# Node stage of a graph layer: two PSUM banks per ScalarE and VectorE instruction, and list gathers placed before the last group of scatters

### Which function is being tuned?

```python
# x: 100000 x 128 float32; 25000 edges, dst sorted before the call; edge_attr: 25000 x 50
h = jnp.maximum(_layernorm(x, axis=-1), 0.0)
W = jax.nn.relu(edge_attr @ mlp_w1 + mlp_b1) @ mlp_w2 + mlp_b2
messages = W * h[dst]
agg = jax.ops.segment_sum(messages, src, num_segments=h.shape[0])
h_new = h + agg
return x + (h_new @ lin_w + lin_b)
```

### What does the change do?

Quads are handled in pairs. One relu on ScalarE empties two banks (1024 columns), and one addition on VectorE takes two. The semaphores `turned`, `relu_done`, `lin_done` and `added` count pairs. TensorE transposes two quads in a row, then multiplies two quads in a row. On ScalarE the relu of a pair stands behind the normalisations of two quads. On VectorE the addition of the first pair stands at the end of the batch's step, and that of the second pair in the next batch's step where the addition of the last quad stood. At the end, GpSimd issues the two gathers of the list before the last group of four scatters instead of after it.

```diff
             for q in range(QUADS):
                 t = LAST * BATCH + q * QUAD
-                sp.wait_ge(added[q], NB)
+                sp.wait_ge(added[q // 2], NB)
...
                 pool.wait_ge(rstd_ready, b + 1)
                 if b:
-                    pool.wait_ge(turned[q], b)
+                    pool.wait_ge(turned[q // 2], b)
...
+            def fetch_list():
+                pool.wait_ge(lidx_ready, 1)
+                nc.gpsimd.indirect_dma_start(
+                    lsrc_i[:, :], None, src_rows,
+                    bass.IndirectOffsetOnAxis(ap=lidx[:, :], axis=0)).then_inc(lsrc_gathered, 16)
+                for s in range(RING):
+                    pool.wait_ge(y_stored[s], 16 * ((NG - s + RING - 1) // RING))
+                nc.gpsimd.indirect_dma_start(
+                    ry[:, :], None, y_dram,
+                    bass.IndirectOffsetOnAxis(ap=lidx[:, :], axis=0)).then_inc(ry_gathered, 16)
+
             for g in range(NG):
+                if g == NG - 1:
+                    fetch_list()
                 for k in range(QUAD):
                     scatter(g, k)
-            pool.wait_ge(lidx_ready, 1)
-            nc.gpsimd.indirect_dma_start(
-                lsrc_i[:, :], None, src_rows,
-                bass.IndirectOffsetOnAxis(ap=lidx[:, :], axis=0)).then_inc(lsrc_gathered, 16)
...
...
             def lin(b, q):
-                pe.wait_ge(relu_done[q], b + 1)
-                if q % 2 == 0 and (not isinstance(b, int) or b):
-                    pe.wait_ge(added[q], b)
+                if q % 2 == 0:
+                    pe.wait_ge(relu_done[q // 2], b + 1)
+                    if not isinstance(b, int) or b:
+                        pe.wait_ge(added[q // 2], b)
...
                 if q % 2 == 0:
-                    bias(b, q, False).then_inc(lin_done[q], 1)
+                    bias(b, q, False)
                     bias(b, q + 1, True)
                 else:
-                    last.then_inc(lin_done[q], 1)
+                    last.then_inc(lin_done[q // 2], 1)
...
                 turn(b, 2)
+                turn(b, 3)
                 lin(b, 0)
-                turn(b, 3)
                 lin(b, 1)
                 if more:
                     turn(b + 1, 0)
+                    turn(b + 1, 1)
...
                 lin(b, 2)
-                if more:
-                    turn(b + 1, 1)
                 lin(b, 3)
...
-            def relu_quad(b, q):
-                act.wait_ge(turned[q], b + 1)
-                nc.scalar.activation(hT[:, q, :], ps[:, q, :], ACT.Relu).then_inc(relu_done[q], 1)
+            def relu_pair(b, h):
+                act.wait_ge(turned[h], b + 1)
+                nc.scalar.activation(hT[:, 2 * h:2 * h + 2, :].rearrange("p q c -> p (q c)"),
+                                     ps[:, 2 * h:2 * h + 2, :].rearrange("p q c -> p (q c)"),
+                                     ACT.Relu).then_inc(relu_done[h], 1)
...
                 norm(b, s, 2, lambda: e_root(0, 0, 2 * QUAD) if last else root(b + 1, s1))
-                relu_quad(b, 0)
                 norm(b, s, 3)
-                relu_quad(b, 1)
+                relu_pair(b, 0)
...
                 norm(b + 1, s1, 0)
-                relu_quad(b, 2)
                 norm(b + 1, s1, 1)
-                relu_quad(b, 3)
+                relu_pair(b, 1)
...
-            def add_quad(b, s, q):
-                dve.wait_ge(lin_done[q], b + 1)
-                x_quad = xs[:, s, q * QUAD:(q + 1) * QUAD, :].rearrange("p t f -> p (t f)")
-                nc.vector.tensor_tensor(x_quad, ps[:, QUADS + q, :], x_quad, ALU.add).then_inc(added[q], 1)
+            def add_pair(b, s, h):
+                dve.wait_ge(lin_done[h], b + 1)
+                x_pair = xs[:, s, 2 * h * QUAD:2 * (h + 1) * QUAD, :].rearrange("p t f -> p (t f)")
+                nc.vector.tensor_tensor(x_pair, ps[:, QUADS + 2 * h:QUADS + 2 * h + 2, :].rearrange("p q c -> p (q c)"),
+                                        x_pair, ALU.add).then_inc(added[h], 1)
...
                 steps[5]()
                 if not first:
-                    add_quad(b - 1, (s + XSLOTS - 1) % XSLOTS, 3)
+                    add_pair(b - 1, (s + XSLOTS - 1) % XSLOTS, 1)
                 steps[6]()
                 stats(4)
                 steps[7]()
                 stats(5, 6, 7)
-                add_quad(b, s, 0)
                 stats(8, 9, 10, 11, 12)
-                add_quad(b, s, 1)
                 stats(13, 14, 15)
...
                 next_steps[0]()
                 next_steps[1]()
-                add_quad(b, s, 2)
+                add_pair(b, s, 0)
                 next_steps[2]()
```

More of the change, by code:

```diff
@@ L158, in build @@
         hn_by_act = sem("hn_by_act")
[L159 to L162, removed]
+        turned = [sem(f"turned{h}") for h in range(2)]
+        relu_done = [sem(f"relu_done{h}") for h in range(2)]
+        lin_done = [sem(f"lin_done{h}") for h in range(2)]
+        added = [sem(f"added{h}") for h in range(2)]
         gathered_early = sem("gathered_early")
@@ L240, in store @@
                 b = i * XSLOTS + s
-                sp.wait_ge(added[QUADS - 1], b + 1)
+                sp.wait_ge(added[1], b + 1)
                 sp.dma_start(out_by_part[:, bass.ts(b, BL)],
@@ L438, in turn @@
                     last = nc.tensor.transpose(ps[:, q, k * P:(k + 1) * P], hn[:, q, k, :], ident[:, :])
-                last.then_inc(turned[q], 1)
+                if q % 2:
+                    last.then_inc(turned[q // 2], 1)
             def bias(b, q, opens):
-                if opens and (not isinstance(b, int) or b):
-                    pe.wait_ge(added[q], b)
                 return nc.tensor.matmul(ps[:, QUADS + q, :], ones3[:, :],
@@ L536, in _ @@
             pe.wait_ge(added[0], NB)
-            pe.wait_ge(added[1], NB)
             rows(0, 0)
@@ L543, in _ @@
             e_lin(0, 0)
-            pe.wait_ge(added[2], NB)
-            pe.wait_ge(added[3], NB)
+            pe.wait_ge(added[1], NB)
             rows(1, 1)
@@ L995, in _ @@
             sources(1, 1)
-            add_quad(LAST - 1, (LAST - 1) % XSLOTS, 3)
+            add_pair(LAST - 1, (LAST - 1) % XSLOTS, 1)
             e_bn_group(2)
             steps[3]()
-            add_quad(LAST, LAST % XSLOTS, 0)
             for step in steps[4:]:
                 step()
+            add_pair(LAST, LAST % XSLOTS, 0)
             e_bn_group(3)
-            for q in range(1, QUADS):
-                add_quad(LAST, LAST % XSLOTS, q)
+            add_pair(LAST, LAST % XSLOTS, 1)
             dve.wait_ge(src_ready, 4)
```

### What does the profiler show before the change?

One profiled execution on the slowest core, in us unless ns is written; L12 is line 12 of the kernel. 1 busy time (PEld: TensorE's weight loads), 2 busy tenths in 40 slices (PEclk: granted clock), 3 DMA queues, 4 the chain that ended last, 5 costly groups with the idle time before them and its releaser, 6 DMA issues.

```text
span 749.2 us, 14408 instructions
## 1 busy us (share of the span) xinstructions
PE 557.1 (74%) x3649; PEld 416.3 (56%) x3649; DVE 562.0 (75%) x2566; ACT 480.9 (64%) x1154; POOL 612.1 (82%) x651
## 2 busy tenths in 40 slices
PE   2999999999999999999999999999998100000000
PEld 2878888888888887888555665556665100000000
DVE  7899999999999999999899999999999100000001
ACT  4799999999999999998677777777776000000000
POOL 4788888888888888888388888888888888888883
PEclk9999999999999999999999999999999555555555
DMA  8599999999999998995466766676667444444431
GB/s 319 196 338 347 328 346 330 339 341 346 331 342 339 339 346 326 351 341 200 130 117 122 121 114 113 114 122 120 116 113 124 36 35 36 36 35 36 35 36 14
DMA packets 79306, 147.39 MB, mean 197 GB/s; under 512 B 9623, under 2 KB 60492, under 8 KB 66990
## 3 DMA queue, kind: packets, MB, share of 16 engines
q1 hardware_dynamic: 44574, 121.26, 46.0%
q0 software_dynamic: 34704, 25.85, 24.6%
HBM read 69.67 MB, written 77.40 MB: 196 GB/s over the span
## 4 chain that ended last, share of the span: by engine, by line
PE 50%; DVE 18%; POOL 17%; issue 10%; DMA 2%; DVEq 1%; ACT 1%; SPq 0%; POOLq 0%
PE ps L453 24%; POOL out_dram L390 16%; PE ps L438 15%; DVE eqs L888 8%; PE ps L444 7%; DVE stat L871 3%; PE ps L525 1%; PE ps L509 1%; DVE xs L914 1%; PE ps L466 1%; DMA out_dram<-xdst,sidx 1%; DVE stat L796 1%; ACT hne L642 1%; PE ps L518 1%; DVEq L871 1%
## 5 line engine op out<-in xcount | busy, mean ns | idle before, releaser
L390 POOL DMA_INDIRECT out_dram<-xdst,sidx x196 | 305.7, 1560 | 70.0 <-issue 52.4
L604 ACT ACTIVATE hn<-xs,chain 128x128 f32<-128x128 f32 x539 | 231.8, 486 | 1.2 <-DVE chain L783 1.2
L355 POOL DMA_INDIRECT xdst<-x_dram,dst_i x196 | 191.2, 975 | 33.1 <-issue 33.1
L453 PE MATMUL ps<-lw_sb,hT 128*128 128x128 f32 x1568 | 213.5, 280 | 0.0
L453 PEld LDWEIGHTS ps<-lw_sb,hT 128*128 128x128 f32 x1568 | 192.3, 193 | 4.2 <-issue 1.2
L796 DVE BATCH_NORM_STATS2 stat<-xs 128x6 f32<-128x128 f32 x784 | 177.8, 274 | 1.6 <-DMA xs<-x_dram 1.6
L791 DVE TENSOR_TENSOR xs<-ps,xs 128x512 f32<-128x512 f32 x196 | 134.2, 685 | 12.2 <-PE ps L444 4.5
L438 PE MATMUL ps<-ident,hn 128*128 128x128 f32 x784 | 128.0, 287 | 13.7 <-POOL hn L349 12.7
L349 POOL TENSOR_SCALAR hn<-xs,chain 128x128 f32<-128x128 f32 x245 | 109.7, 451 | 20.3 <-DVE chain L783 12.8
L438 PEld LDWEIGHTS ps<-ident,hn 128*128 128x128 f32 x784 | 86.3, 143 | 63.1 <-issue 53.4
L888 DVE SCALAR_TENSOR_TENSOR eqs<-ps,srcg,before 128x384 bf16<-128x384 f32 x196 | 116.9, 608 | 0.0
(11 more groups left out here) (103 smaller groups left out, 510.5 us busy)
## 6 DMA issues: line engine op xcount, KB each, us to landing
xs<-x_dram SPq DMA_DIRECT2D x48, 1024.0 KB, 7.2
out_dram<-xs SPq DMA_DIRECT2D x48, 1024.0 KB, 5.2
y_dram<-xdst SPq DMA_DIRECT2D x49, 256.0 KB, 2.5
xs<-attr_t_dram SPq DMA_DIRECT2D x49, 100.0 KB
xdst<-x_dram,dst_i POOLq DMA_INDIRECT x196
out_dram<-xdst,sidx POOLq DMA_INDIRECT x196, 3.3
xs<-x_dram SPq DMA_DIRECT2D x2, 512.0 KB, 4.1
out_dram<-xs SPq DMA_DIRECT2D x4, 256.0 KB
```

The source lines that it names most:

```text
L355: nc.gpsimd.indirect_dma_start(xdst[:, t, :], None, x, bass.IndirectOffsetOnAxis(ap=dst_i[:, t:t + 1], axis=0)).then_inc(gathered_early if ...
L390: nc.gpsimd.indirect_dma_start(out, bass.IndirectOffsetOnAxis(ap=sidx[:, t:t + 1], axis=0), xdst[:, t, :], None, compute_op=ALU.add).then_ ...
L453: last = nc.tensor.matmul(ps[:, QUADS + q, k * P:(k + 1) * P], hT[:, q, k * P:(k + 1) * P], lw_sb[:, :], start=(q % 2 == 0 and k == 0), st ...
L604: last = nc.scalar.activation(hn[:, q, k, :], xs[:, s, t, :], ACT.Identity, bias=chain[:, s, 7, t:t + 1], scale=chain[:, s, 6, t:t + 1])
```

### How long did it take before?

| what | value |
| --- | --- |
| median of 3 runs | 752.32 us (751.13 to 752.82) |
| profiled execution: its time, its span | 750.95 us, 749.2 us |
| PE busy | 557.1 us (74%) |
| DVE (VectorE) busy | 562.0 us (75%) |
| ACT (ScalarE) busy | 480.9 us (64%) |
| POOL (GpSimd) busy | 612.1 us (82%) |
| GpSimd gather, L355 | 196 of 975 ns, from 50 to 340 us 28.0 us idle before 167 of them |
| GpSimd normalisation, L349 | 245 of 451 ns, from 50 to 340 us 6.6 us idle before 209 of them |
| GpSimd scatter, L390 | 196 of 1560 ns, started 1.86 us apart |
| stretch 50 to 340 us | PE 100% busy, DVE 98%, ACT 91%, POOL 88% |

### Did it help?

The edit cost 5.0% of the run time.

The changed kernel takes 789.22 us (median of 4 runs, 787.95 to 790.39) against 752.45 us before: ratio 1.0500, 95% interval 1.0478 to 1.0522. It is slower, as forecast, but by 36.8 us and not by 24, and it lies above the range of 764 to 784.

The account below looks back on a forecast made before the run. The prediction took a loop over VectorE, ScalarE and TensorE as the new bound: 7.5 us a batch, 0.55 over GpSimd's 6.96, 26 us over some 47 batches. 752.3 + 26 - 2 = 776 us, range 764 to 784.

Parts of the forecast that it names:

- The main cause: Node stage: a loop through VectorE, ScalarE and TensorE grows past GpSimd's 6.96 us a batch and becomes the bound.
- the size of the loop: Node stage: the loop's terms sum to 7.5 us a batch, 0.55 over 6.96; over some 47 batches 26 us.
- The addition with the chain's end: Loop term on VectorE: addition to the end of shift, plus about 0.53 for 512 more columns, 1.57 us.
- the six normalisations: Loop term: six normalisations before a relu on ScalarE, 2.32 us.
- the handovers: Loop term: four handovers of some 0.03 us, 0.1 us.
- The relu of two banks: Loop term on ScalarE: 0.58 plus about 0.37, 0.95 us.
- the products of two quads with their biases: Loop term on TensorE: both quads of products with the biases between, 0.99 + 0.53 + 1.06, 2.58 us.
- What the wider instructions bring: Node stage: some 0.2 us a batch saved on ScalarE and 0.15 on VectorE, off the path.
- The edge stage moves as a whole: Edge stage: bound by GpSimd's scatters, one every 1.86 us, it moves back by the whole 26 us.
- The end: Kernel's end: the last addition no longer waits for the list gathers' landing and VectorE's small chain, about 2 us less.
- The other side: Node stage rival: more overlap keeps the loop under 6.96 us, only the tail counts, 750 us; chance of faster 0.08.

### Why the forecast of slower was right and its size was not

**The main cause, right.** The forecast said that pairing makes a loop over VectorE, ScalarE and TensorE longer than the 6.96 us of a batch before, which GpSimd's work fills, so that the loop sets the time. It is so: the chain's last two steps stand behind the addition of the second pair on VectorE, the next batch's six normalisations wait for them, the relu of the pair stands behind those six on ScalarE, both quads' products wait for the relu, and the next addition waits for the products. One turn is 7.81 us, a batch took 6.96 before, and the first scatter of the edge stage starts 38.6 us later. With the addition moved behind the chain, and everything else still in pairs, the kernel takes 751.35 us instead of 789.22 and a batch 7.01 us. With it moved two small steps and one tile's statistics earlier it takes 813.14 us and 8.30 us a batch. With VectorE left as changed and the relu put between the normalisations of the two quads (and one quad's transposes behind the products) it takes 764.75 us and 7.29 us a batch, so the order on ScalarE and TensorE counts too; those two moves were not tried apart. With the additions in pairs, the relus in quads and the list gathers moved it takes 751.58 us. The Trainium skill, PSUM — Partial Sum Buffer, section Engine vs sequencer instructions, says that the queues of ScalarE, VectorE and GpSimd are strictly first in, first out. The trace agrees: VectorE idles 0.92 us ahead of the paired addition, while the chain's last steps, which ScalarE is waiting for, and the statistics of twelve tiles stand behind it.

**The step that failed: the size of the loop.** The forecast added the loop up to 7.5 us from five terms; it measured 7.81. The addition with the chain's end (forecast 1.57, measured 1.58) and the six normalisations (2.32, 2.33) were right, and so were the handovers (0.1, 0.12). The relu of two banks was put at 0.95, as one bank's 0.58 and 0.37 for 512 more columns; no row showed that 0.37, and the runs show 0.42 (1003 ns less 579), so it took 1.00. The term that failed is the products of two quads with their biases: 2.58 against 2.78. I took one quad's products to the next bias as 0.99 us and one quad's products as 1.06 us, both from places where TensorE came straight from transposes. In the loop the first quad starts after a wait for the relu and takes 1.09 us to its bias; the biases take 0.53 us as forecast; the second quad starts behind the biases, with the weight load idle 0.42 us beforehand, and takes 1.16 us. The first case stood in the trace of the kernel before, where products that start 0.07 us after their relu take 1.08 us to the bias:

```profile
207.28 1.15 PE L453 MATMUL ps<-lw_sb,hT 128*128 128x128 f32 x8
...
208.36 0.60 PE L444 MATMUL ps<-lb_sel,ones 3*128 3x512 bf16 x2
```

The second case did not stand there, as transposes and no products came right behind biases. Such transposes took 0.66 us in place of 0.60, a hint that what follows a bias takes longer; why it does, no run shows. 0.3 us is 4% of the loop, but what counts is the excess over 6.96: 0.85 us instead of 0.55. Over some 45 batches (38.6 / 0.85; the forecast took 47) the node stage lost 38.6 us where 26 were forecast. These 12.6 us are most of what is missing: 15.3 us between the profiled executions (39.3 against 24), 13.2 us between the forecast of 776 and the median of 789.22. Of the 0.3 us a batch, the products make 0.20, the relu 0.05, and the other terms the rest.

**What the wider instructions bring: off the path, as forecast, but more than forecast.** The forecast put the time saved at some 0.2 us a batch on ScalarE and 0.15 on VectorE and said that it is off the path. A batch has two pairs, and the measured durations save 0.31 us on ScalarE and 0.30 on VectorE. With both in pairs and the second addition moved behind the chain, the kernel takes 751.35 us, no different from before (ratio 0.9988 to 1.002). There GpSimd's four gathers, five normalisations and the short gaps between them fill the 7.01 us of a batch. That they are the bound is read from the trace; no run took work from GpSimd. The Trainium skill, Perfetto Trace Analysis, section Optimizing Scalar/DVE Operations, says that grouping can improve throughput if the engine is saturated. The trace bears out the saving per instruction (1003 ns for twice 579). But VectorE, 98% busy from 50 to 340 us before, is 99% busy in the kernel with the addition moved, although its instructions for a batch had become shorter: there the first step of the chain is recorded with 0.41 us on average, where the changed kernel has 0.19. So a share of 98% did not mean that VectorE set the pace.

**The edge stage moves as a whole, nearly right.** It begins 38.6 us later and its scatters then take 2.3 us more than before, apart from the two gathers. The forecast had it move back by the node stage's loss alone. The cause of these 2.3 us was not isolated; what goes with them is told below.

**The end, right.** For the two list gathers issued before the last four scatters about 2 us less was forecast. With them moved alone, the kernel takes 749.3 us against 751.1, ratio 0.9973 (0.9959 to 0.9987).

**The other side.** The forecast's rival, that the loop stays under 6.96 us by more overlap, did not arise: the terms follow one another with handovers of 0.03 to 0.05 us.

### What carries over to other kernels?

Before you fuse instructions of several engines, write down each loop that closes over one round of the pipeline, in each engine's program order and not by data alone, and add it up: here a wide addition ahead of two small chain steps and one tile's statistics was worth 5% of the kernel. Where a loop has to exceed the bound, what counts is its excess over that bound, so take every term from a row in the same situation (behind a wait, behind another kind of matmul); an error of 4% of the loop was a third of the loss. And fusing on one engine moves the place where the instructions of others may stand: half of the change taken back was worse than the whole (815.71 us with quad additions in their old places under paired relus), while one addition moved behind the chain's last two steps took the whole loss away (751.35 us).

### What did the runs show of the hardware that was not expected?

Pairing the additions on VectorE changed how its loop in the edge stage runs, far from the edit. These are VectorE's waits for nothing that the profile shows, in the changed kernel from 410 to 720 us, and then in the kernel before in the same stretch (columns: who waits for whom, us in total, times, longest):

```profile
DVE chain L745 <- issue: 21.8, 5, 5.7
DVE stat L868 <- issue: 5.0, 4, 1.7
```

```profile
DVE chain L747 <- issue: 1.6, 4, 0.4
```

The long stalls fall on the first step of a chain (L745), five times in a stage in which VectorE's loop runs five rounds; four shorter ones fall on statistics (L868). The queue that brings instructions moved about twice as much. Its line (packets, MB, share) before, and then in the changed kernel:

```profile
q14 instruction: 21, 0.17, 0.1%
```

```profile
q14 instruction: 40, 0.33, 0.1%
```

The same is seen in all four other kernels with paired additions (21.3 to 22.5 us of waits at the chain's first step, 40 or 41 packets, 2468 VectorE instructions), and not with quad additions under paired relus or with the gathers moved alone (20 and 21 packets, 2566 instructions). That instructions are fetched anew in each round fits these numbers, but it wasn't tried by itself. TensorE's granted clock, 1.00 from 360 to 560 us before, reads 0.87 to 0.91 in the four stretches of 40 us from 440 to 600 us in the changed kernel, where TensorE pauses with VectorE (25.7 us waiting for L911) and is busy 32.6 to 33.2 us of 40 instead of 37.5 to 37.9. Both numbers are means of a stretch and lie between its two levels, 2.4 and 1.2 GHz. Little of all this reaches the end, as GpSimd's scatters, one every 1.86 us before, run on beside it: with both additions and relus in pairs and the loop removed, the kernel is about 2 us slower than the kernel with the gathers moved alone (751.35 against 749.3 us).
